# Prologue of a two-layer recurrent kernel: bias marks, loads, table and weight splits rearranged

**Profile.** The page is one execution under the profiler, slowest core; times in us unless marked ns, Lnnn a source line. Parts: engine busy times, 40 slices in busy tenths (PEclk is TensorE's granted clock), DMA queues, the critical chain, the costliest instruction groups (busy, mean ns, idle before and its releaser), DMA issues.

```text
span 1214.8 us, 90900 instructions
## 1 busy us (share of the span) xinstructions
PE 1178.7 (97%) x38725; PEld 1130.8 (93%) x38725; DVE 1018.1 (84%) x7695; ACT 781.1 (64%) x4102; POOL 316.1 (26%) x1073
## 2 busy tenths in 40 slices
PE   4999999999999999999999999999999999999995
PEld 4999999999999999999999999999999999999995
DVE  5788888888888888888888888888888888888886
ACT  4566666666666666666666666666666666666663
POOL 4222321322321322222232222232222222213211
PEclk8899999999999999999999999999999999999996
DMA  6000000000000000000000000000000000000000
GB/s 261 5 9 9 5 9 10 9 9 9 5 9 9 9 9 10 5 9 9 9 9 9 5 9 9 9 9 9 4 9 9 9 9 8 5 9 9 9 9 7
DMA packets 6084, 17.89 MB, mean 15 GB/s; under 512 B 784, under 2 KB 4912, under 8 KB 5296
## 3 DMA queue, kind: packets, MB, share of 16 engines
q1 hardware_dynamic: 5680, 12.09, 2.6%
HBM read 7.89 MB, written 4.19 MB: 10 GB/s over the span
## 4 chain that ended last, share of the span: by engine, by line
PE 93%; DVE 4%; issue 1%; ACT 1%; DMA 0%; POOLq 0%; POOL 0%; ACTq 0%
PE b_i_hid L406 32%; PE b_f_o L406 27%; PE b_g_out L406 22%; PE b_mem L406 12%; DVE cell_terms_at L360 1%; DVE z_f L300 1%; DVE h_all L327 1%; DVE wx_parts L295 0%; DMA stage<-wx 0%; DVE h_parts L333 0%; DVE wh_parts L295 0%; DVE h_parts L337 0%; DVE z_g L300 0%; ACT wx_parts L257 0%; DVE mem L391 0%
## 5 line engine op out<-in xcount | busy, mean ns | idle before, releaser
L406 PE MATMUL b_i_hid<-h_parts,wh_parts 128*128 128x16 f16 (+2 forms) x12288 | 544.6, 172 | 16.8 <-DVE h_parts L337 9.6
L406 PEld LDWEIGHTS b_i_hid<-h_parts,wh_parts 128*128 128x128 f16 x12288 | 420.4, 96 | 46.8 <-DVE h_parts L337 31.1
L406 PE MATMUL b_f_o<-h_parts,wh_parts 128*128 128x32 f16 (+1 forms) x8192 | 375.4, 177 | 1.1 <-issue 0.8
L406 PE MATMUL b_g_out<-h_parts,wh_parts 128*128 128x32 f16 (+1 forms) x8192 | 360.2, 175 | 0.2
L406 PEld LDWEIGHTS b_f_o<-h_parts,wh_parts 128*128 128x128 f16 x8192 | 273.4, 96 | 7.3 <-issue 1.5
L406 PEld LDWEIGHTS b_g_out<-h_parts,wh_parts 128*128 128x128 f16 x8192 | 278.0, 96 | 0.8 <-issue 0.2
L239 POOL TENSOR_TENSOR xs<-h_all,xs 128x64 f32<-128x64 f32 x128 | 41.1, 321 | 843.6 <-DVE h_all L381 843.6
L300 DVE TENSOR_REDUCE z_hid<-b_i_hid 128x16 f32<-128x32 f32 x512 | 98.2, 192 | 111.5 <-PE b_i_hid L406 109.4
L265 ACT ACTIVATE f_gate<-z_f 128x16 f32<-128x16 f32 x512 | 110.6, 216 | 125.3 <-DVE z_f L300 125.3
L277 ACT ACTIVATE hid_fours<-z_hid 128x16 f32<-128x16 f32 x512 | 118.5, 232 | 106.2 <-DVE z_hid L300 96.0
L272 ACT ACTIVATE o_gate<-z_o 128x16 f32<-128x16 f32 x512 | 110.4, 216 | 109.5 <-DVE z_o L300 108.3
(11 more groups left out here) (55 smaller groups left out, 1997.7 us busy)
## 6 DMA issues: line engine op xcount, KB each, us to landing
out<-xs SPq DMA_DIRECT2D x32, 128.0 KB, 1.7
xs<-x SPq DMA_DIRECT2D x1, 3840.0 KB, 17.2
stage<-wx SPq DMA_DIRECT2D x1, 1024.0 KB, 5.1
stage<-wh SPq DMA_DIRECT2D x1, 1024.0 KB, 5.8
stage<-wx SPq DMA_DIRECT2D x1, 768.0 KB, 7.2
stage<-wh SPq DMA_DIRECT2D x1, 768.0 KB, 8.6
xs<-x SPq DMA_DIRECT2D x1, 256.0 KB, 5.3
bias<-biases SPq DMA_DIRECT2D x2, 8.0 KB, 4.4
```

Source lines behind the costliest of these rows:

```text
L406: return nc.tensor.matmul(o, w, rhs, start=start, stop=True, skip_group_check=True)
```

**Old kernel.**

| what | value |
|---|---|
| time, median of 3 runs | 1218.76 us (1218.38 to 1221.13) |
| the profiled execution's own time | 1216.88 us |
| span of the profiled execution | 1214.8 us |
| busy: TensorE (PE), VectorE (DVE), ScalarE (ACT), GpSimd (POOL) | 97%, 84%, 64%, 26% |
| granted TensorE clock, mean | 0.983 |
| HBM read, written | 7.89 MB, 4.19 MB |

**Reference program.**

```python
# layer 0, for each step t
a = x[:, t] @ Wx + b + h @ Wh
i, f, o = sigmoid(a[:, :256]), sigmoid(a[:, 256:512]), sigmoid(a[:, 512:768])
g = tanh(a[:, 768:])
c = f * c + i * g
h = o * tanh(c)                      # x1 = x + h
# layer 1, for each step t
hid, out = split(sigmoid(concat(x1[:, t], h1) @ w_W + w_b))
mem = x1[:, t] @ wx_W + wx_b + hid * (h1 @ wh_W + wh_b)
h1 = out * h1 + (1 - out) * tanh(mem)   # result = x1 + h1
```

**Modification.**

- Marks: GpSimd makes a 64 x 16 matrix `unit` with two small `affine_select`; VectorE spreads it into `chosen` with 22 copies that read it by broadcast. VectorE also takes over the memsets of `bias_rows` and `chosen`.
- Loads: the first part of x goes ahead of wx0; the initial state and the biases are loaded on ScalarE's queue.
- Table: the sigmoid table is loaded by hand ahead of the splits.
- Splits: wx0 and wh0 are split half by half (k = 0, 1), after the state and the bias rows on VectorE; wx1 and wh1 are split in eight pieces of 384 columns, one at the head of each of slots 1 to 8, on ScalarE (high) and VectorE (low).
- First inputs: TensorE multiplies with the high parts of wx0 first, then with the low parts.

```diff
@@ -53,7 +53,8 @@
         SPAN = CH * S
         bias = sb("bias", [2 * LOW, P])
         bias_rows = sb("bias_rows", [P, P], F16)
-        full = sb("full", [2 * LOW, NG * CH * S], F16)
+        full = sb("full", [2 * LOW, NB], F16)
+        unit = sb("unit", [2 * LOW, NB], F16)
         chosen = sb("chosen", [P, NG * CH * S], F16)
         cond = sb("cond", [P, S])
 
@@ -114,8 +115,9 @@
         dma_x0, dma_x, dma_small = sem("dma_x0"), sem("dma_x"), sem("dma_small")
         dma_w = {n: sem("dma_" + n) for n in WCOLS}
         out_stored = sem("out_stored")
-        rows_zero, full_set, chosen_ready = sem("rows_zero"), sem("full_set"), sem("chosen_ready")
-        hi_ready, lo_ready = sem("hi_ready"), sem("lo_ready")
+        rows_zero, full_set, unit_ready, chosen_ready = sem("rows_zero"), sem("full_set"), sem("unit_ready"), sem("chosen_ready")
+        hi_ready = {n: sem("hi_ready_" + n) for n in WCOLS}
+        lo_ready = {n: sem("lo_ready_" + n) for n in WCOLS}
         factors_zero = sem("factors_zero")
         bias_split, bias_ready = sem("bias_split"), sem("bias_ready")
         state_hi, state_ready = sem("state_hi"), sem("state_ready")
@@ -144,7 +146,9 @@
         def staged(n):
             return stage[:, STAGE_AT[n]:STAGE_AT[n] + K * WCOLS[n]].rearrange("p (k c) -> p k c", k=K)
 
-        ORDER = ["wx0", "wh0", "wx1", "wh1"]
+
+        PIECE = M1 * P // 2
+        PIECES = [(n, k, first) for n in ("wx1", "wh1") for k in range(K) for first in (0, PIECE)]
         FIRST = 8 * HC
         SLOTS = STEPS + LAG
 
@@ -167,11 +171,8 @@
 
         @block.sync
         def _(sp):
+            sp.dma_start(xs[:, 0:FIRST * S], x[:, 0:FIRST * S]).then_inc(dma_x0, 16)
             sp.dma_start(staged("wx0"), wx0).then_inc(dma_w["wx0"], 16)
-            sp.dma_start(xs[:, 0:FIRST * S], x[:, 0:FIRST * S]).then_inc(dma_x0, 16)
-            sp.dma_start(cond[:, :], state0).then_inc(dma_small, 16)
-            for at in (0, LOW):
-                sp.dma_start(bias[at:at + NB, :], biases).then_inc(dma_small, 16)
             sp.dma_start(staged("wh0"), wh0).then_inc(dma_w["wh0"], 16)
             sp.dma_start(staged("wx1"), wx1).then_inc(dma_w["wx1"], 16)
             sp.dma_start(staged("wh1"), wh1).then_inc(dma_w["wh1"], 16)
@@ -186,28 +187,17 @@
 
         @block.gpsimd
         def _(pool):
-            pool.memset(bias_rows[:, :], 0.0).then_inc(rows_zero, 1)
+            pool.memset(full[:, :], VS).then_inc(full_set, 1)
+            pool.wait_ge(full_set, 1)
+            for at in (0, LOW):
+                pool.affine_select(out=unit[at:at + LOW, :], in_=full[at:at + LOW, :], compare_op=ALU.is_equal, fill=0.0,
+                                   base=0, pattern=[[-1, NB]], channel_multiplier=1).then_inc(unit_ready, 1)
+            pool.wait_ge(unit_ready, 2)
             pool.memset(i_pairs[:, :], 0.0)
             pool.memset(keep_pairs[:, :], 0.0)
             for n, factor in enumerate((0.0, 1.0, 0.0, 1.0)):
                 ins = pool.memset(fourth(hid_fours, n), factor)
             ins.then_inc(factors_zero, 1)
-            pool.memset(full[:, :], VS).then_inc(full_set, 1)
-            pool.wait_ge(full_set, 1)
-
-            pool.memset(chosen[2 * LOW:P, :], 0.0).then_inc(chosen_ready, 1)
-            PAIRED = GROUPS.index("cand")
-            for at in (0, LOW):
-                for first, count, pattern in (
-                        (0, PAIRED, [[-K, PAIRED], [0, CH], [-1, K], [0, B]]),
-                        (PAIRED, 2, [[0, CH], [-1, K], [0, B], [-K, 2]])):
-                    names = " ".join("abcd")
-                    sizes = dict(zip("abc", (n for _, n in pattern)))
-                    here = slice(first * SPAN, (first + count) * SPAN)
-                    pool.affine_select(out=chosen[at:at + LOW, here].rearrange(f"r ({names}) -> r {names}", **sizes),
-                                       in_=full[at:at + LOW, here].rearrange(f"r ({names}) -> r {names}", **sizes),
-                                       compare_op=ALU.is_equal, fill=0.0, base=-K * first, pattern=pattern,
-                                       channel_multiplier=1).then_inc(chosen_ready, 1)
 
             def steps(t, n):
                 return t.rearrange("p (t k b) -> p t k b", t=n, k=K)
@@ -230,7 +220,6 @@
             def x_group(g):
                 split(xs[:, g * XG * S:(g + 1) * XG * S], x_scaled, x_parts, g % 2, XG, g + 1, x_up, x_hi, x_split)
 
-            pool.wait_ge(chosen_ready, 5)
             pool.wait_ge(dma_x0, 16)
             x_group(0)
             for c in range(1, CHUNKS + 3):
@@ -252,14 +241,28 @@
 
         @block.scalar
         def _(act):
-            for n in ORDER:
+            act.dma_start(cond[:, :], state0).then_inc(dma_small, 16)
+            for at in (0, LOW):
+                act.dma_start(bias[at:at + NB, :], biases).then_inc(dma_small, 16)
+            act.preload_act_table(ACT.Sigmoid)
+
+            def high(n, k, first, count):
+                here = slice(first, first + count)
+                act.activation(wparts[n][:, 0, k, here], staged(n)[:, k, here], ACT.Copy, scale=WS).then_inc(hi_ready[n], 1)
+
+            for n in ("wx0", "wh0"):
                 act.wait_ge(dma_w[n], 16)
-                act.activation(wparts[n][:, 0], staged(n), ACT.Copy, scale=WS).then_inc(hi_ready, 1)
+                for k in range(K):
+                    high(n, k, 0, WCOLS[n])
             act.wait_ge(factors_zero, 1)
 
             def slot(t):
                 u = t - LAG
                 c, tt = t // CH, t % CH
+                if 1 <= t <= len(PIECES):
+                    n, k, first = PIECES[t - 1]
+                    act.wait_ge(dma_w[n], 16)
+                    high(n, k, first, PIECE)
                 if t < STEPS:
                     act.wait_ge(z_f_ready, t + 1)
                     act.activation(f_gate[:, :], z_f[:, :], ACT.Sigmoid, scale=1 / ACC).then_inc(f_ready, 1)
@@ -288,13 +291,11 @@
         def _(dve):
             V = nc.vector
 
-            def low(i):
-                n = ORDER[i]
-                dve.wait_ge(hi_ready, i + 1)
-                for k in range(K):
-                    ins = V.scalar_tensor_tensor(out=wparts[n][:, 1, k], in0=staged(n)[:, k], scalar=WS,
-                                                 in1=wparts[n][:, 0, k], op0=ALU.mult, op1=ALU.subtract)
-                ins.then_inc(lo_ready, 1)
+            def low(n, k, first, count, waits):
+                here = slice(first, first + count)
+                dve.wait_ge(hi_ready[n], waits)
+                V.scalar_tensor_tensor(out=wparts[n][:, 1, k, here], in0=staged(n)[:, k, here], scalar=WS,
+                                       in1=wparts[n][:, 0, k, here], op0=ALU.mult, op1=ALU.subtract).then_inc(lo_ready[n], 1)
 
             def add_parts(z, sums, done):
                 V.tensor_reduce(z[:, :], sums.rearrange("p m b q -> p (m b) q"), AX.X, ALU.add).then_inc(done, 1)
@@ -302,9 +303,26 @@
             def h_part(t, q):
                 return t[:, :, :, q]
 
-            low(0)
+            V.memset(bias_rows[:, :], 0.0).then_inc(rows_zero, 1)
+
+            V.memset(chosen[2 * LOW:P, :], 0.0).then_inc(chosen_ready, 1)
+            V.memset(cell[:, :], 0.0).then_inc(cell_ready, 1)
+            dve.wait_ge(unit_ready, 2)
+
+            def marks(n):
+                return unit[:, K * n:K * (n + 1)].unsqueeze(1).unsqueeze(3).to_broadcast([2 * LOW, CH, K, B])
+
+            PAIRED = GROUPS.index("cand")
+            for n in range(PAIRED):
+                V.tensor_copy(chosen[0:2 * LOW, n * SPAN:(n + 1) * SPAN].rearrange("r (t k b) -> r t k b", t=CH, k=K),
+                              marks(n)).then_inc(chosen_ready, 1)
+            both = chosen[0:2 * LOW, PAIRED * SPAN:].rearrange("r (t k b two) -> r t k b two", t=CH, k=K, two=2)
+            for n in range(2):
+                for t in range(CH):
+                    ins = V.tensor_copy(both[:, t, :, :, n], unit[:, K * (PAIRED + n):K * (PAIRED + n + 1)].unsqueeze(2)
+                                        .to_broadcast([2 * LOW, K, B]))
+                ins.then_inc(chosen_ready, 1)
             dve.wait_ge(dma_small, 48)
-            V.memset(cell[:, :], 0.0).then_inc(cell_ready, 1)
             c3 = halves(cond[:, :])
             V.tensor_scalar_mul(h_part(h0_parts, 0), c3, VS)
             V.tensor_scalar_mul(h_part(h1_parts, 0), c3, VS)
@@ -319,8 +337,9 @@
             dve.wait_ge(bias_split, 1)
             V.scalar_tensor_tensor(out=bias_rows[LOW:LOW + NB, :], in0=bias[LOW:LOW + NB, :], scalar=WS,
                                    in1=bias_rows[LOW:LOW + NB, :], op0=ALU.mult, op1=ALU.subtract).then_inc(bias_ready, 1)
-            for i in range(1, len(ORDER)):
-                low(i)
+            for n in ("wx0", "wh0"):
+                for k in range(K):
+                    low(n, k, 0, WCOLS[n], k + 1)
 
             def second_state(u):
                 dve.wait_ge(mix_terms, 2 * u + 2)
@@ -343,6 +362,9 @@
```

(24 more changed lines are left out.)

**Outcome.** The kernel needs nearly the same time, 0.43% less.

The changed kernel takes 1212.42 us (median of 11 runs, 1210.37 to 1218.02) against 1218.37 us of the kernel before in the same comparison (median of 11, 1216.64 to 1222.15). The ratio is 0.9957, 95% interval 0.9942 to 0.9973: 5.95 us by the medians. The profiled execution took 1213.7 us, its span is 1212.0 us, and the granted clock of the whole is 0.986.

The account below looks back on a forecast made before the run. The TensorE, VectorE and ScalarE chain bounds each slot; VectorE's queue sets its start in the prologue. First gate at 14.3 instead of 20.7 us gains 6.4 us, less 0.8 us for pieces: 5.6 us, 1213.2 us, range 1210.3 to 1216.0 us.

Parts of the forecast that it names:

- who is last: Prologue: VectorE's queue sets when the chain starts; its splits finish last, with wh0 ready near 13.3 us.
- TensorE's products fit beside them: Prologue: TensorE's bias and input products fit beside VectorE's low-part splits, with no time charged for them.
- forecast at 14.3 us: Slot 0: first gate at 14.3 us instead of 20.7, a gain of 6.4 us.
- 6.2 us: Prologue: biases, issued first on ScalarE's queue, land near 1.8 + 4.4 = 6.2 us.
- 2.1 us: Prologue: state and bias rows take VectorE 13.23 - 11.11 = 2.1 us after the biases land.
- 5.0 us: Prologue: low parts of wx0 and wh0 take VectorE 2.50 us each if nothing contends, 5.0 us together.
- 1.0 us: Slot 0: first products and reduction add about 1.0 us after wh0 is ready.
- The step that no table load follows the first reduction: Slot 0: no table load stands between first reduction and first gate; before, it took 1.28 us.
- charged 0.8 us in all: Eight slots with pieces: 0.1 us given back in each, as the low part must wait for the high one.
- The rival, pieces paid for in full in every slot: Eight slots: pieces' 0.45 + 0.37 us exposed, costing 6.6 us, ending at 1219.0 us; no separate chance given.
- a half-rate clock falling on other slots: Slots: half-rate TensorE clock falls on other slots, a smaller risk worth about 1 to 2 us.
- The forecast of 5.6 us: Whole kernel: gain of 6.4 - 0.8 = 5.6 us, to 1213.2 us.

**Why the prediction was right, and where its steps were not.**

**Main cause.** The first gate comes 6.45 us earlier, at 14.24 instead of 20.69 us, and nothing of it is given back in the slots that hold the pieces of the second layer's splits: from gate 0 to gate 8, the first gates of slots 0 and 8, it is 18.17 us before and after. Two parts make it up, read from the traces: TensorE's first product starts at 8.34 instead of 13.34 us (5.00 us), and the 1.28 us load of the sigmoid table no longer stands between the first reduction and the first gate. The 0.17 us left are VectorE's last low parts, which held the first reduction of the kernel before a little past TensorE's products. A further 0.76 us comes in slots 8 and 9, in which TensorE is busy throughout and its granted clock is 1.00 instead of 0.68. The timed difference, 5.95 us (ratio 0.9957, interval 0.9942 to 0.9973, that is 3.3 to 7.1 us), agrees with 6.45 us; the 7.21 us of gate 10 lie a little above it.

**The parts are not a sum of separate gains; each was needed.** Undone one at a time in the changed kernel, the first gate moves from 14.24 us to 17.36 us with state and bias rows behind wx0's low parts, to 20.21 us with the marks on GpSimd, to 16.85 us with the second layer's splits ahead of slot 0. Those three alone add up to 11.7 us, more than the whole gain: in the changed kernel VectorE is done only 0.7 us before TensorE gets to the products that want its parts, and whichever engine is put back becomes the last.

**The step that failed: who is last.** The prediction let VectorE's splits end the prologue (wh0 ready near 13.3 us) and said that TensorE's products fit beside them. For the kernel before this held, by the 0.17 us above; for the changed kernel it was the other way round: VectorE was done at 12.85 us, TensorE's bias and input products ran without a gap from 8.34 to 13.51 us. The run with the state and bias rows behind wx0's low parts, which changes VectorE's order but not its sum, shows it: TensorE started 3.13 us later and the first gate came 3.12 us later, while VectorE stood idle for 3.35 us. The first gate was forecast at 14.3 us and came at 14.24 us because its misses cancel, which is luck: the biases landed at 6.9 instead of 6.2 us, the state and bias rows took 1.3 instead of 2.1 us and the low parts 4.6 instead of 5.0 us, the end was set by another engine 0.7 us after VectorE's, and the first slot's products, reduction and the way to the gate took 0.7 instead of 1.0 us.

**Why the state and bias rows took 1.3 and not 2.1 us.** The 2.1 us were read from a stretch in which GpSimd worked too. With GpSimd's large selects put back, one VectorE instruction of 128 x 16 took 1.33 us instead of 0.18 us, and GpSimd's two casts 1.35 and 1.30 us instead of 0.33 us each beside VectorE's low parts. The Trainium skill, page "SBUF — State Buffer", section "Who interferes with whom", says that VectorE in some forms and GpSimd share a port pair by an exclusive lock, so that the later one is blocked for the whole instruction; this trace agrees, since the stretched VectorE instruction, begun at 6.70 us beside a select that ran from 6.27 to 8.00 us, ended at 8.03 us, and the casts lasted about as long as the low parts beside them (1.23 and 1.31 us).

**Table.** The step that no table load follows the first reduction was right in full. The load lasts 1.28 us in every trace; without the load by hand it stood between the reduction and the gate and cost 1.30 us (the gate moved by 0.85 us only, since TensorE's products were done 0.43 us sooner in that run). The Trainium skill, page "ScalarE: Activation LUTs", section "What ACT_TABLE_LOAD costs", gives about 1283 ns for the load, and the trace agrees; the further 1380 ns of drain that it gives are not seen here, where the gate starts 0.02 us behind the load's end, and the measurement decides. The load by hand is the only one in the changed kernel's trace; the kernel before has two, one ahead of the first split and one ahead of the first gate.

**Pieces in the slots.** The second layer's splits, moved into slots 1 to 8, were charged 0.8 us in all and measured at nothing: from gate 0 to gate 8 it is 18.17 us before and after. TensorE's mean granted clock in that stretch differs, 0.62 before and 0.72 after; but without the table load by hand, at 0.62, the stretch took 18.18 us with the pieces in it, so the clock hides no cost. The pieces are even longer than estimated (0.56 us and more on VectorE instead of 0.45, 0.51 us on ScalarE instead of 0.37); in slot 2 they end just as TensorE's sum arrives. The rival, pieces paid for in full in every slot, is out: ahead of slot 0 the same eight pieces cost 2.6 us, and taking them out of the slots made the slots no shorter (18.23 us).

**The clock in slots 8 and 9.** The prediction named a half-rate clock falling on other slots as a risk of 1 to 2 us. The clock did move, and it helped. From gate 0 to gate 10 the four traces with the pieces in the slots take 22.66 to 22.69 us, wherever their first gate lies (14.24 to 20.21 us); the two without, the kernel before and the run with the splits ahead of slot 0, take 23.44 and 23.57 us. From gate 8 to gate 10 the granted clock is 1.00 in all of the first kind, 0.68 and 0.62 in the others. So the place of the pieces goes with the gain of about 0.8 us; why the clock is back at its full level earlier with them isn't shown. The forecast of 5.6 us left out this gain and charged the pieces with 0.8 us that the runs don't show, so its closeness to 5.95 us is in part luck.

**The lead in the profiled pair shrinks to about 3 us by the end, and the time does not.** The profiled execution before took 1216.88 us, 1.5 us under its kernel's median of 1218.37; the one after took 1213.7 us, 1.3 us over its median of 1212.42. The single waits of TensorE that the profile puts down to nothing (5.5 us in the changed kernel's trace, 1.7 us in that of before) all lie behind the prologue, the first at 52 us. They came to 4.6 to 6.2 us in the four other changed kernels as well, so one trace of before alone can't tell whether the change brings more of them. If the change added 3.8 us of waits to every execution, the gain would be 7.2 - 3.8 = 3.4 us, a ratio of 0.9972, at the very edge of the measured interval. With the marks on GpSimd gate 10 is 1.26 us earlier than before, so 2.5 us of loss would be left, a ratio of 1.0021; the interval there is 0.9962 to 1.0009. So the times speak against waits of that size in every execution, but don't exclude a smaller part. What causes these waits stays open.

**What to carry to other kernels.**

For a prologue, write down for each engine when it is done and find the one that is last, rather than adding up the queue of the engine that looks busiest; when several are nearly level, moving one of them alone brings little. Put what opens the busiest follower (here 1.3 us of bias rows that let TensorE begin 5 us of products) ahead of long work on the same queue that is wanted later. Short preparatory pieces fit at no cost into the idle time at the head of a step, if the wait there is for another engine and is about as long as the piece.

**What the runs showed of the hardware that was not expected.**

GpSimd and VectorE stretched each other several times over in the prologue: with the marks on GpSimd its two casts took 2.58 us beside VectorE's low parts and 0.57 us without them, and its two subtractions 2.65 us instead of 0.87 us. These 3.8 us outweigh the 1 us by which the marks were done sooner than expected, and the first gate of that run came 2.6 us later than expected. And TensorE's first products ran at 107 ns per 128 columns (1.2 GHz) after it had stood idle until 8.3 us, while the granted clock in the rows read 1.00; the step to 55 ns came at 12.6 us in one run and after 13.5 us in another with the same start, which moved the first gate by 0.43 us. The Trainium skill, page "TensorE: Matmul & The Clock Gate", section "Wait — 56ns, not 53.3ns?", gives 106.7 and 55.6 ns for 128 columns at the two levels, and both traces agree.
